# Mixer in front of two attention layers: six row transfers, another bank for the chunk sums, and a copy on another engine

## The diff under test

The heads are laid out even ones first in `cum` (`row_of`), so that one DMA per part and side brings both halves: six transfers per sequence in place of twelve. The chunk sums' `start` gets the bank `psY` of the output and they are issued ahead of the second differences; one turn of B moves from step one to step zero. The third intra batch moves from step seven into the next sequence's projections. The copy of the second norm's turned result (`XT`) moves from ScalarE to VectorE, ahead of the scan of the next sequence.

```diff
-TURNS_OF_B, COPIES_OF_B = {1: (1, 2), 2: (3, 4), 3: (5,)}, {1: (0,), 2: (1, 2), 3: (3, 4), 4: (5,)}
+TURNS_OF_B, COPIES_OF_B = {0: (1,), 1: (2,), 2: (3, 4), 3: (5,)}, {1: (0, 1), 2: (2,), 3: (3, 4), 4: (5,)}
+def row_of(h):
+    return (h % 2) * (MH // 2) + h // 2
-    ring_banks = psP + psD + psG + [psI]
-    held = [["B0", "X", "C5", "start", "Bt2", "Bt5", "dS1", "sT1"], ["B2", "B5", "C7", "fade", "Bt3", "dS0", "sT0"],
+    ring_banks = psP + psD + psG + [psI, psY]
+    held = [["B0", "X", "C5", "Bt1", "Bt3", "dS0", "sT0"], ["B2", "B5", "C7", "fade", "Bt4", "dS1", "sT1"],
             ["B4", "B7", "C6", "D0"], ["B6", "C0", "C1", "D1"], ["B1", "C2", "C3", "G0"], ["B3", "C4", "G1"],
-            ["Bt0", "Bt1", "Bt4"]]
+            ["Bt0", "Bt2", "Bt5"], ["start"]]
...
+        if name == "start":
+            has(eng, gate_done, s)
+            return ring_banks[b]
...
-                for e in range(2):
-                    of, at = cum_parts[32 * part + e:32 * part + MH:2, :], NS * e + part
-                    sp.dma_start(of_i[at:at + 1, :, :], of).then_inc(rows_done[1], 16)
-                    sp.dma_start(of_j[at + 3:at + 4, :, :], of).then_inc(rows_done[1], 16)
+                of = cum_parts[32 * part:32 * part + MH, :]
+                sp.dma_start(of_i[part:P:NS, :, :], of).then_inc(rows_done[1], 16)
+                sp.dma_start(of_j[part + 3:P:NS, :, :], of).then_inc(rows_done[1], 16)
...
             if b == 0:                       # intra, on TensorE
                 has(pe, xs_done, s)
                 has(pe, gate_done, s)
+                has(pe, start_done, s)
...
-            project("B0 B2 B4 B6 B1 B3")
+            project("B0 B2 B4 B6")
+            if before:
+                intra(BATCHES - 2, s - 1)
+            project("B1 B3")
             if before:
                 intra(BATCHES - 1, s - 1)
...
             turn_B(0, s)
+            chunk_sums()
             for k in range(MH // 2):
                 if k:
                     products(k)
                 if k + 1 < MH // 2:
                     differences(k + 1)
-                if k == 0:
-                    chunk_sums()
...
-                if k in (3, 5, 7):
+                if k in (3, 5) or k == 7 and not after:
                     intra((k - 3) // 2, s)
...
-        def second_norm(s):                  # ScalarE
-            has(act, x1T_full, s)
-            act.activation(XT[:, bass.ds(s * T, T)], psI[:, :], ACT.Copy).then_inc(xT2_done[1], 1)
+        def second_norm(s):                  # VectorE
+            has(dve, x1T_full, s)
+            dve.tensor_copy(XT[:, bass.ds(s * T, T)], psI[:, :]).then_inc(xT2_done[1], 1)
...
+                if before and k == TURN_AT:
+                    second_norm(s - 1)
                 if after and k == 7:
                     cumulate(s + 1)
```

More of the change, by code:

```diff
@@ L164, in mixer_phase @@
     part_done = counted("part_done", 4)
-    rest_done, rows_done = counted("rest_done", 2), counted("rows_done", 16 * 12)
+    rest_done, rows_done = counted("rest_done", 2), counted("rows_done", 16 * 6)
     xb_done, xs_done = counted("xb_done", 1), counted("xs_done", 1)
@@ L214, in mixer_phase @@
         "act": [norm_done[0]["csq"], xnT_done, la_done, xs_done, bc_done,
-                start_done, fade_done, decay_done, bt_done, xT2_done],
+                start_done, fade_done, decay_done, bt_done],
         "dve": [norm_done[n][k] for n in range(2) for k in ("mean", "centred", "ve", "xn")]
                + [norm_done[1]["csq"], part_done, gate_done, cum_done, rest_done, xb_done, ag_done,
-                  xf_done, delta_done, state_done, mix_done, x1_done],
+                  xf_done, delta_done, state_done, mix_done, x1_done, xT2_done],
         "pool": [norm_done[0]["rstd"], norm_done[1]["rstd"], plus_done, causal_done, from_gate_done],
@@ L243, in own_bank @@
     def own_bank(eng):
-        has(eng, bt_done, NB - 1, 5)
+        has(eng, bt_done, NB - 1, 6)
     def ring_freed(eng):
@@ L311, in turn_first @@
             if s:
-                has(pe, bt_done, s - 1, 5)
+                has(pe, bt_done, s - 1, 6)
             turn_norm(0, s)
@@ L598, in body @@
                     act.activation(silu_first[:, :], w_rest[:, W_BB - W_SPLIT:W_BB - W_SPLIT + 1], ACT.Silu)
-                if before and k == TURN_AT:
-                    second_norm(s - 1)
         over_sequences(act, first, body, early)
-        return {"turn": lambda: second_norm(NB - 1)}
     def gpsimd(pool, early):
@@ L837, in vector @@
                 "squares": squared, "variance": lambda: norm(1, NB - 1, 2),
-                "norm": lambda: norm(1, NB - 1, 3)}
+                "norm": lambda: norm(1, NB - 1, 3), "turn": lambda: second_norm(NB - 1)}
     return {"sync": sync, "tensor": tensor, "scalar": scalar, "gpsimd": gpsimd, "vector": vector, "freed": freed,
@@ L1858, in _ @@
             early, main, ends_of = layers["scalar"](act)
-            ends = mixer["scalar"](act, early)
-            ends_of |= {(0, 1, 1, "C"): ends["turn"]}
+            mixer["scalar"](act, early)
             main()
@@ L1874, in _ @@
             ends_of |= {(0, 0, 0, "C"): ends["combine"], (0, 0, 1, "B"): ends["out"], (0, 0, 1, "end"): ends["sums"],
-                        (0, 0, 2, "end"): ends["squares"], (0, 0, 3, "end"): ends["variance"], (0, 1, 0, "end"): ends["norm"]}
+                        (0, 0, 2, "end"): ends["squares"], (0, 0, 3, "end"): ends["variance"], (0, 1, 0, "end"): ends["norm"], (0, 1, 1, "end"): ends["turn"]}
             main()
@@ L1894, in constants @@
         for h in range(MH):
-            r = 32 * part + h
+            r = 32 * part + row_of(h)
             c[r, C_NAT:C_NAT + D] = head == h
@@ L1939 @@
         wm[r, W_G + h * CH:W_G + (h + 1) * CH] = a[n + "W_gate"][h].T
-        wm[r, W_LA + h] = a[n + "W_logA"][h, 0]
+        wm[r, W_LA + row_of(h)] = a[n + "W_logA"][h, 0]
         half = slice((h % 2) * NS, (h % 2) * NS + NS)
@@ L1946 @@
     for c in range(NT):
-        wm[32 * c:32 * c + MH, W_BLA] = a[n + "b_logA"][:, 0]
+        for h in range(MH):
+            wm[32 * c + row_of(h), W_BLA] = a[n + "b_logA"][h, 0]
     rows = np.stack([bxbc[:, 0:CH].reshape(D), a[n + "b_out"]])
```

## The computation

```python
logA = einsum('hoc,bthc->btho', W_logA, x)[..., 0] + b_logA[:, 0]   # 16 heads of 8 channels
XBC  = silu(einsum('hoc,bthc->btho', W_XBC, x) + b_XBC)             # X: 8, B: 64, C: 64 per head
cum  = cumsum(swapaxes(logA, 1, 2), axis=-1)
diff = cum[..., :, None] - cum[..., None, :]
A_ss = where(causal, exp(where(causal, diff, 0)), 0)
Y    = einsum('bhij,bjhc->bihc', A_ss * einsum('bihn,bjhn->bhij', Cm, Bm), X)
out  = (gate * Y).reshape(B, T, D) @ W_out.T + b_out                # gate = W_gate x + b_gate
```

## Baseline

| | |
|---|---|
| time, median of 3 | 1006.86 us (1006.24 to 1009.23) |
| profiled execution | 1014.1 us, its span 1012.3 us |
| PE busy | 945.4 us (93%) |
| DVE busy | 830.4 us (82%) |
| ACT busy | 708.8 us (70%) |
| POOL busy | 647.5 us (64%) |
| mean granted TensorE clock | 0.978 |
| PE busy in 100 to 134 us (one stretch of the mixer) | 31.98 of 34 us |
| PE busy in 168 to 200 us, at a granted clock of 0.84 | 29.78 of 32 us |
| row transfers | 48 for `of_i`, 48 for `of_j`, 8 KB each |

### One profiled run, no edit

The page is one execution under the profiler, slowest core; times in us unless marked ns, Lnnn a source line. Parts: engine busy times, 40 slices in busy tenths (PEclk is TensorE's granted clock), DMA queues, the critical chain, the costliest instruction groups (busy, mean ns, idle before and its releaser), DMA issues.

```text
span 1012.3 us, 30802 instructions
## 1 busy us (share of the span) xinstructions
PE 945.4 (93%) x12018; PEld 696.9 (69%) x12018; DVE 830.4 (82%) x1621; ACT 708.8 (70%) x1262; POOL 647.5 (64%) x509
## 2 busy tenths in 40 slices
PE   5999999999987789999999999999999999999987
PEld 2766665766665667677777776777777777777765
DVE  3578887788878988988889889888889888889863
ACT  5697787688773557677686776867767668677663
POOL 1434633643647777787787787877868778787730
PEclk9799999899997999999999999999999999999999
DMA  3400000000003101010010101001011101011000
GB/s 113 134 6 7 3 6 6 3 7 6 5 25 88 25 23 28 17 34 17 22 28 18 33 18 28 23 20 31 23 23 35 37 23 39 18 43 28 23 17 22
DMA packets 21035, 27.96 MB, mean 28 GB/s; under 512 B 3292, under 2 KB 13084, under 8 KB 20508
## 3 DMA queue, kind: packets, MB, share of 16 engines
q1 hardware_dynamic: 20892, 25.98, 10.0%
HBM read 8.18 MB, written 2.10 MB: 10 GB/s over the span
## 4 chain that ended last, share of the span: by engine, by line
PE 49%; POOL 20%; issue 11%; DVE 11%; ACT 8%; DMA 1%; SPq 0%; POOLq 0%; DVEq 0%; ACTq 0%
PE f_bank L1124 12%; POOL f_ssq L1569 8%; PE m_G L462 6%; POOL f_rot L1573 5%; PE f_bank L1309 4%; PE f_bank L1166 4%; PE f_bank L1332 3%; POOL f_rot L1560 3%; PE f_bank L1294 3%; DVE f_hT_rest L1615 2%; PE m_Y L346 2%; ACT m_CT L563 2%; PE f_bank L1286 2%; DVE f_ssq L1759 2%; PE m_diff L480 2%
## 5 line engine op out<-in xcount | busy, mean ns | idle before, releaser
L1560 POOL TENSOR_TENSOR f_rot<-f_rot,f_by_sin 128x512 f32<-128x512 f32 x128 | 169.1, 1325 | 107.1 <-DVE f_by_sin L1752 107.1
L631 POOL TENSOR_SCALAR_AFFINE_SELECT m_AG<-m_AG 128x512 f32<-128x512 f32 x128 | 97.3, 782 | 149.0 <-DVE m_AG L799 149.0
L1569 POOL TENSOR_TENSOR f_ssq<-f_ssq,half_neg 128x16 f32<-128x16 f32 x64 | 187.5, 2930 | 5.3
L1573 POOL TENSOR_TENSOR f_rot<-f_rot,f_ssq 128x1024 f32<-128x1024 f32 x64 | 122.6, 1915 | 10.0 <-POOL f_ssq L1569 1.3
L799 DVE TENSOR_TENSOR m_AG<-m_G,m_decay 128x512 f32<-128x512 f32 x128 | 82.5, 686 | 43.3 <-PE m_G L462 34.7
L1805 DVE TENSOR_REDUCE f_top<-f_bank 128x4 f32<-128x512 f32 x128 | 87.7, 686 | 21.5 <-PE f_bank L1332 21.5
L1749 DVE TENSOR_TENSOR f_rot<-f_bank,f_cos 128x512 f32<-128x512 f32 x128 | 87.5, 684 | 18.9 <-ACT f_sq L1459 18.4
L1459 ACT ACTIVATE f_sq<-f_bank 128x512 f32<-128x512 f32 x128 | 75.8, 592 | 35.0 <-PE f_bank L1124 29.2
L1472 ACT ACTIVATE f_V_here<-f_bank 128x512 f32<-128x512 f32 x64 | 38.3, 599 | 82.3 <-PE f_bank L1124 82.1
L1124 PE MATMUL f_bank<-f_wqkv_first,f_hT_first 128*128 128x512 f32 x192 | 94.8, 494 | 0.0
L1807 DVE TENSOR_TENSOR f_less<-f_bank,f_top 128x512 f32<-128x512 f32 x128 | 88.5, 692 | 4.4
(11 more groups left out here) (171 smaller groups left out, 2427.0 us busy)
## 6 DMA issues: line engine op xcount, KB each, us to landing
f_V_prev<-f_V_here SPq DMA_DIRECT2D x112, 130.0 KB, 2.3
f_w<-wf SPq DMA_DIRECT2D x2, 1557.0 KB, 7.3
X<-x SPq DMA_DIRECT2D x8, 256.0 KB, 2.8
out<-X SPq DMA_DIRECT2D x7, 256.0 KB, 3.3
m_w_whole<-wm SPq DMA_DIRECT2D x1, 1096.0 KB, 6.7
m_of_i<-m_cum_parts SPq DMA_DIRECT2D x48, 8.0 KB
m_of_j<-m_cum_parts SPq DMA_DIRECT2D x48, 8.0 KB
const<-consts SPq DMA_DIRECT2D x1, 720.0 KB, 4.5
```

Source lines behind the costliest of these rows:

```text
L631: pool.affine_select(ag, ag, pattern=[[0, NT], [1, P]], compare_op=ALU.is_ge, fill=0.0, base=0, channel_multiplier=-1).then_inc(causal_don ...
L1560: pool.tensor_tensor(rot[:, u % 2, part], rot[:, u % 2, part], by_sin[:, part], ALU.add).then_inc(rot_done[0], 1)
L1569: pool.tensor_tensor(rnorm[:, :], ssq_c[:, :], half_neg[:, :], ALU.pow).then_inc(rnorm_done[0], 1)
L1573: pool.tensor_tensor(heads, heads, rnorm[:, :].unsqueeze(2).broadcast_to([P, 2 * HEADS, DH]), ALU.mult).then_inc(unit_done[0], 1)
```

## On the chip

Slower: a run takes 0.58% more time than it did.

The kernel takes 1013.71 us (median of 7, 1011.02 to 1015.93) against 1008.05 us before (median of 7, 1006.24 to 1010.71) in the same comparison: ratio 1.0058, interval 1.0039 to 1.0077, slower. The profiled execution took 1015.49 us, its span 1013.6 us at a mean granted clock of 0.988.

The account below looks back on a forecast made before the run. Sequences of some 35 us were taken as bounded by POOL's masks, VectorE's back-to-back work from the scan and ScalarE's silus and table load. Terms +0.5 and -0.5 to -1.0 summed to about zero: 1006.7 us, range 1003.0 to 1010.0.

Parts of the forecast that it names:

- the batch's move: Sequence boundary: moved intra batch fills PE's 0.90 us wait, but the batch behind still waits for POOL's masks; no gain counted.
- The copy on VectorE: Boundary: about 0.7 us more on VectorE before the scan; x_spread slips 0.05 to 0.1 us, six times, +0.5 us.
- The way to slower that the forecast named: VectorE's copy passes whole into each boundary, 0.7 us in seven places, PE 0.1 us late each: 1012 us; slower 0.16.
- The earlier rows: Start of the differences: buy nothing, as ScalarE's table load ends at 213.00, after PE's start at 211.69.
- the sequence where ScalarE had waited 0.55 us for its differences: One sequence whose differences came late to ScalarE: earlier rows worth about -0.5 us, perhaps twice.
- Chunk sums and the turn of B: Between products 0 and 1: fit in about 0.55 and 0.6 us; a turn less in step one gives nothing.

## Review

### Why the prediction was wrong

The forecast was 1006.7 us, no change, in a range of 1003 to 1010; the kernel took 1013.71 us, 0.58% more than before (1008.05 us).

The main cause is the third intra batch (32 small matmuls on TensorE that apply the masked products), moved from the last step of a sequence in between the next sequence's B projections. With that one move undone the kernel took 1009.46 us, ratio 1.0000 to before (0.9985 to 1.0015), and the period of a sequence (from one start of `m_gate` on VectorE to the next) fell from 35.65 to 35.08 us. What the move does is bring the first four projections forward until one of them, B6, finds its PSUM bank still held by the last exponential. B6 then no longer runs in full beside B0, B2 and B4, on other partitions of TensorE, and the four take 1.56 us in place of 0.96. With only B6 put behind the moved batch, and the batch left where the change had it, the time was 1010.49 us, ratio 1.0005 (0.9990 to 1.0020), at a period of 35.18 us. That kernel cuts the projections in two as the change does, so the cut as such is worth at most the 0.10 us between 35.18 and 35.08.

- The forecast gave the batch's move no term in its sum, on the ground that the moved batch fills 0.90 us in which TensorE waited for GpSimd's masks. This is the step that failed. The 0.90 us stood on a row of weight loads (PEld), not of matmuls, and matmuls ran meanwhile: the row of the matmuls ahead reaches to 201.88 (200.86 and 1.02), and the batch behind the masks began at 201.95. Where the masks came early (the kernel with the batch alone back), the batch began 0.95 us after the start of the two projections ahead of it, against 1.09 us before. So the masks held TensorE up by 0.14 us, and there was no hole of 0.90 us to fill. The forecast also took the order of the projections as free, and did not ask which bank each needs and who runs beside it.
- The copy on VectorE was to make the spread of X over the heads (`x_spread`), which ScalarE makes after a sum on VectorE, slip by 0.05 to 0.1 us at each boundary, +0.5 us in all. It did not. In the two kernels with the batch back, which differ in the copy alone, VectorE's sum started 0.43 us later behind the turn of the second norm with the copy on VectorE (7.08 against 6.65 us), but `x_spread` started 0.14 us earlier (7.90 against 8.04). The period was 35.66 us with the copy back on ScalarE and 35.65 with it on VectorE; with the batch back as well, 35.19 and 35.08. The copy on VectorE is if anything 0.1 us a boundary better, and there it ends the 0.14 us of waiting for the masks. The way to slower that the forecast named, this copy passing whole into each boundary, was the wrong one.
- The earlier rows were to buy nothing at a usual boundary, since ScalarE's silus and the table load end later. This was borne out. With batch and copy both back, and the six transfers left, the kernel stood at 1.0012 (0.9997 to 1.0026) and the period at 35.19 us, against 35.17 before, though TensorE's 0.32 us of waiting for rows had gone.
- In the sequence where ScalarE had waited 0.55 us for its differences the earlier rows were to be worth 0.5 us, perhaps twice. In that profiled execution more hung on it: TensorE was idle for 1.77 us, the granted clock stood at 0.50 from 175 to 184 us, and the sequence took 39.89 us in place of 35.17, which is 4.7 us. Such rows came in no profile with six transfers. But that execution took 1014.1 us where the median was 1008.05, so in the typical run there was next to nothing of it to gain.
- Chunk sums and the turn of B were to cost and bring nothing. This was borne out by the kernel with batch and copy back, as far as its interval reaches.

The sizes: 0.48 us at each of seven boundaries is 3.4 us. The comparison with the kernel before gives 5.9 us (0.0058 of 1008, interval 3.9 to 7.8). The pair of kernels that differ in the batch alone, both with the copy on ScalarE, gives 3.2 us; the other such pair, with the copy on VectorE, differs by 0.57 us a period (4.0 us over seven) and by 4.3 us in the time (1013.71 and 1009.46 us, from two comparisons). The periods were read at full clock; the first sequences and the beginning of the attention layers run at a clock that falls and rises at other moments in each profile. About 2.5 us of the first comparison (0.5 to 4.4 by its interval) was not traced to a line. In the profiles 733.6 us lie behind the start of the last sequence's `m_gate`, against 731.4 before, but it is 733.7 with the batch alone back, which was no slower than before; so these 2 us do not go with the batch. Whether they are more than the spread between executions stays open.

### What to carry to other kernels

A gap on the weight-load row is no gap of TensorE: before filling it, check where the matmul ahead ends, or when the next one starts in a kernel where the wait is gone. Small matmuls on different partitions shared TensorE's time here, so that a group of two, three or four took one round of about 1 us (1.06, 1.07, 0.96). Before moving a group earlier, ask for each member who frees its bank, and put one that is late into the next group. When transfers or other work are taken away and the engine that really ends last has its own queue (here sixteen silus and a table load on ScalarE), the gain is nil in the usual sequence; what they were worth shows only where they came late. And a profile in which they did, 6 us above the median here, is not the run to forecast from.

### What the runs showed of the hardware that was not expected

Two masks on GpSimd took 2.14 us where VectorE's scan, which reads two inputs in SBUF, began 0.39 us into them (196.06 and 196.45), and 1.23 us where it began 0.98 us into them, behind a copy out of PSUM (194.94 and 195.92). Taken singly, the masks of the first case took 0.64 and 1.54 us, and the second ended at 198.20, 0.43 us behind the scan. It was 2.14 us at this place in the three kernels with the copy on ScalarE and 1.23 us in the three with it on VectorE. The copy moved to VectorE thus freed GpSimd about 0.9 us earlier. The Trainium skill, "SBUF — State Buffer", section "SBUF: two separate sides", states that a VectorE operation with two SBUF inputs and a GpSimd operation that reads SBUF exclude each other on a shared port pair, the first to start holding it for its whole instruction. The 2.14 us agree: the second mask, which began while the scan ran, took 0.90 us longer than the first, less than the scan's 1.32 us. The other way round is not shown by the 1.23 us, where the scan began 0.25 us ahead of the masks' end and took 1.32 us as ever; spans on GpSimd are rough. In the kernel before, the hold-up made the masks end at 201.90, about when TensorE came to need them; it cost TensorE the 0.14 us named above.

A projection of 32 partitions costs about 1 us of TensorE alone (B6: two matmuls, 197.12 to the next batch at 198.13, the first of them still beside its neighbours' second) and four of them together 0.96 us.
